# Cumulative sums of the gates placed first in their gaps of a recurrent attention kernel

## The edit

In the lists of pieces by gap, the second sum of each gate pair and the sums of the other gate are put in front of the V half, or of the two `wo` halves, of their gap. What each gap holds stays the same.

```diff
     if c % 2 == 0:
-        gaps = [gk, gc + cum[0][0:1], [v[0], cum[0][1]], [v[1], cum[1][0]], wo + cum[1][1:2],
+        gaps = [gk, gc + cum[0][0:1], [cum[0][1], v[0]], [cum[1][0], v[1]], cum[1][1:2] + wo,
                 q[0:2] + col, q[2:3], q[3:4]]
     else:
-        gaps = [k[0:2], k[2:4], gk, [gc[0], cum[0][0], gc[1], cum[0][1]], [v[0], cum[1][0]],
-                [v[1], cum[1][1]], wo[0:1] + col, wo[1:2]]
+        gaps = [k[0:2], k[2:4], gk, [gc[0], cum[0][0], gc[1], cum[0][1]], [cum[1][0], v[0]],
+                [cum[1][1], v[1]], wo[0:1] + col, wo[1:2]]
```

## The program it belongs to

```python
xn = layernorm(x)
q, k, v = xn @ W_q, xn @ W_k, xn @ W_v                     # per head
aK = sigmoid(xn @ Wg_K + bg_K); aC = sigmoid(xn @ Wg_C + bg_C)
# for each token t:
C_prev = aC[..., None] * C
G = aK[..., None] * G + k[..., :, None] * einsum('bhk,bhkv->bhv', k, C_prev)[..., None, :]
S = aK[..., :, None] * aK[..., None, :] * S + k[..., :, None] * k[..., None, :]
C = C_prev + q[..., :, None] * v[..., None, :]
o = einsum('bhk,bhkv->bhv', q, einsum('bhij,bhjv->bhiv', S, C) - G)
# and at the end
y = x + o @ W_o + (gelu(xn @ ternary(W1).T + b1) @ ternary(W2).T + b2)
```

## Where the time went without the edit

| what | value |
|---|---|
| median of 3 runs | 2011.06 us (2009.2 to 2013.29) |
| span of the profiled execution, slowest core | 2004.7 us (all cores: 1993.7 to 2004.7); this execution is not one of the three and has no other time on record |
| TensorE matmul busy, whole span | 1875.6 us, 94% |
| ScalarE busy, whole span | 885.1 us, 44% |
| VectorE busy, whole span | 810.4 us, 40% |
| TensorE busy, 500 to 700 us | 186.52 of 200 us |
| ScalarE busy, 500 to 700 us | 122.48 of 200 us |
| TensorE busy, 1250 to 2004 us | 748.55 of 754 us |
| mean granted TensorE clock | 0.990 to 0.993 of full speed |

### Profiler output for the unedited kernel

The page is one execution under the profiler, slowest core; times in us unless marked ns, Lnnn a source line. Parts: engine busy times, 40 slices in busy tenths (PEclk is TensorE's granted clock), DMA queues, the critical chain, the costliest instruction groups (busy, mean ns, idle before and its releaser), DMA issues.

```text
span 2004.7 us, 45718 instructions; the slowest of 8 cores (1993.7 to 2004.7 us)
## 1 busy us (share of the span) xinstructions
PE 1875.6 (94%) x17920; PEld 1230.7 (61%) x18096; DVE 810.4 (40%) x1435; ACT 885.1 (44%) x1672; POOL 42.5 (2%) x43
## 2 busy tenths in 40 slices
PE   3689999999999999989999999999999999999999
PEld 1456556665666556655665766676676666666774
DVE  1256556565577677677755221111111110111110
ACT  3255665666566666566655422233332222223330
POOL 1000000000000000000000000000000000000000
PEclk8899999999999999999999999999999999999999
DMA  9954455445545665666559960111111111011111
GB/s 170 187 134 134 130 143 130 120 128 138 154 122 142 182 183 163 161 158 171 136 106 157 166 179 27 61 64 43 64 64 64 64 64 63 33 54 64 43 53 42
DMA packets 227847, 223.41 MB, mean 111 GB/s; under 512 B 172564, under 2 KB 172724, under 8 KB 227640
## 3 DMA queue, kind: packets, MB, share of 16 engines
q1 hardware_dynamic: 221256, 207.38, 38.6%
q0 software_dynamic: 6384, 13.11, 4.1%
HBM read 142.33 MB, written 49.28 MB: 96 GB/s over the span
## 4 chain that ended last, share of the span: by engine, by line
PE 76%; DMA 5%; issue 4%; ACT 4%; SPq 4%; another core or an unknown queue 3%; DVE 2%; ACTq 0%; DVEq 0%
PE pD L565 13%; PE pD L761 11%; PE pB L743 10%; PE pU L743 10%; PE pD L546 8%; PE pS L761 5%; PE pT L761 5%; PE pD L596 5%; DMA wstage<-w 2%; SPq L270 2%; ACT e_scr L803 1%; DMA Kt<-IAKp 1%; ACT V_tm L797 1%; PE pD L574 1%
## 5 line engine op out<-in xcount | busy, mean ns | idle before, releaser
L904 ACT ACTIVATE h_fm<-pU,b_sb 128x256 bf16<-128x256 f32 x240 | 113.5, 473 | 482.6 <-PE pU L743 482.6
L743 PE MATMUL pU<-xn_fm,W1T 128*128 128x256 bf16 x1920 | 229.2, 273 | 1.9 <-ACT h_fm L904 1.9
L743 PE MATMUL pB<-xn_fm,W1T 128*128 128x256 bf16 x1920 | 229.2, 273 | 0.0
L743 PEld LDWEIGHTS pU<-xn_fm,W1T 128*128 128x128 bf16 x1920 | 187.8, 98 | 27.1 <-issue 2.2
L743 PEld LDWEIGHTS pB<-xn_fm,W1T 128*128 128x128 bf16 x1920 | 187.9, 98 | 21.7
L904 ACT ACTIVATE h_fm<-pB,b_sb 128x256 bf16<-128x256 f32 x240 | 113.5, 474 | 95.2 <-PE pB L743 95.2
L803 ACT ACTIVATE e_scr<-pD 128x512 f32<-128x512 f32 x128 | 76.2, 596 | 153.1 <-PE pD L565 152.5
L1120 DVE TENSOR_TENSOR outB_sb<-pT,xB_sb 128x512 f32<-128x512 f32 x16 | 11.1, 691 | 322.4 <-PE pT L761 322.4
L565 PE MATMUL pD<-wgc_sb,xn_fm 128*128 128x512 bf16 x511 | 129.3, 398 | 5.3 <-issue 2.9
L959 DVE TENSOR_TENSOR M_sb<-pU,consts_s 128x512 bf16<-128x512 f32 x128 | 82.4, 685 | 127.4 <-PE pU L654 127.4
L565 PE MATMUL pD<-wv_sb,xn_fm 128*128 128x512 bf16 x465 | 113.0, 379 | 19.6 <-ACT V_tm L797 16.7
(11 more groups left out here) (137 smaller groups left out, 2910.3 us busy)
## 6 DMA issues: line engine op xcount, KB each, us to landing
wstage<-w SPq DMA_DIRECT2D x128, 512.0 KB, 4.8
x_sb<-x SPq DMA_DIRECT2D x32, 512.0 KB, 4.4
xB_sb<-x SPq DMA_DIRECT2D x32, 512.0 KB, 4.7
y<-outB_sb SPq DMA_DIRECT2D x32, 512.0 KB, 2.9
ypart<-out_sb SPq DMA_DIRECT2D x32, 256.0 KB, 3.8
w1scr<-wout SPq DMA_DIRECT2D x32, 256.0 KB, 5.1
w2scr<-wout SPq DMA_DIRECT2D x32, 256.0 KB, 4.8
yp_sb<-ypart SPq DMA_DIRECT2D x32, 256.0 KB, 5.2
```

Of the source, the lines that this page charges most:

```text
L743: mm = e.matmul(f1_banks[fc % 4][:, 0:256], w1_piece(fc, k), xn_fm[t % 2][:, 256 * k:256 * (k + 1)], start=(k == 0), stop=(k == 7), skip_g ...
L904: e.activation(h_fm[p % 2][:, 256 * fc:256 * (fc + 1)], f1_banks[fc % 4][:, 0:256], AF.Gelu, bias=b1_sb[:, fc:fc + 1]).then_inc(s_h, 1)
```

## Timing with the edit

Slower: a run takes 1.6% more time than it did.

The kernel with the new order takes 2043.76 us (median of 4 runs, 2039.99 to 2044.81); the kernel before took 2010.13 us beside it. The medians are 33.6 us apart. The ratio over the runs, which is not the quotient of the two medians (1.0167), is 1.0157, 95% interval 1.0136 to 1.0179. In some executions of any of these kernels the cores of a die have a lower clock throughout and take longer; medians in this document leave out the executions so lengthened, and means over several executions leave out the dies with such cores.

What follows compares the result with a forecast made beforehand. The prediction took TensorE as the bound in the first 1,200 us, idling for PSUM banks that ScalarE evicts. Odd chunks' 16 us plus even chunks' 13 us made 29 us, 2040 us; with some absorbed it said 2037 us, range 2020 to 2050.

Steps and rivals of the forecast that it cites:

- the bound that the prediction named: First 1,200 us: TensorE, idling where a dense piece waits for ScalarE to evict the piece two places earlier from its PSUM bank.
- the waits were put at 29 us: First 1,200 us: 16 us lost in odd chunks and 13 us in even ones, giving 2040 us.
- an allowance of 3 us: Whole kernel: forecast lowered from 2040 to 2037 us because some loss should be absorbed where ScalarE is less behind.
- The prediction named both: Odd chunks: second gate sum waits for spC's softplus (ends 598.49), V for its bank's exponentials (end 599.46).
- 1.1 us lost in each of 15: Odd chunks: net loss from the later V start after what is given back, 16 us in all.
- 2.1 us less 0.4 and about 0.5: Odd chunks: V starts 2.1 us later; the sum done ahead returns 0.4, old waits on V's eviction and IAKp about half.
- 0.8 us in each of 16: Even chunks: net loss from V, the next sum and V's second half waiting on ScalarE, 13 us in all.
- its three waits: Even chunks: V for the first sum's bank (0.6 us), next sum until 624.1, V's second half until 624.7.
- Some should be absorbed: Chunks where ScalarE is less behind than in the two examined: part of the loss vanishes, 2040 us becoming 2037.
- Getting the exponentials earlier wins nothing: First 1,200 us: no gain from earlier exponentials, since TensorE does not wait for VectorE's products of them.

## Looking back

### Why the prediction was right, and where it was off

The direction was right, and so was the bound that the prediction named: in this stage TensorE waits for its PSUM banks, and so for the order of work in ScalarE's queue. The size, 2037 us said and 2043.76 us measured, inside 2020 to 2050, is in part luck: the waits were put at 29 us before an allowance of 3 us and came to about 22, and 10 to 13 us of lost clock, which the prediction had at nothing, filled the gap. Point by point:

- **The main cause.** The first sum of the second gate now directly follows the second sum of the first gate. In ScalarE's queue a softplus (1.15 us) and two exponentials (0.6 us each, started 0.5 us apart) stand between, and V's first half can't have its bank before they are through. In the odd chunks V started 2.9 us after step a instead of 0.7 us. This swap alone, in an otherwise old kernel, made the time 1.1% longer (2034.1 us beside 2009.7 us); both swaps of the odd chunks 1.2%; those of the even chunks 0.3%.
- **V is held by its bank, not by the softplus as such.** The prediction named both, and the bank as the one that ends last. With the wait for the softplus taken away in the odd chunks, 14.2 us of waits on it vanished, V's wait for the exponentials grew by 14.1 us, V started 2.87 us after step a in both kernels, and the ratio stayed, 1.0170 against 1.0157.
- **Odd chunks, "1.1 us lost in each of 15".** (The terms given, 2.1 us less 0.4 and about 0.5, make 1.2.) The waits were sized about right, the chunk was not. An odd chunk became 1.84 us longer. Of that, about 0.9 us is half clock (26.0 us more of it per core, all in odd chunks; half of it is lost, 13.0 us, or 0.9 us for each of 15 chunks), the rest, 0.9 us, is what the new order costs at full clock.
- **The missing term: TensorE's clock.** The prediction had no term for it; this is the step that failed. In about half of the odd chunks (49 of 104) the clock falls at V's start, behind two pauses of 1.30 and 0.59 us, and in one such stretch at 1.2 GHz eight matmuls of V take 3.00 us and not 1.89. The mean granted clock fell from 0.9913 to 0.9851, 13 us; over all executions the lost clock grew from 20.1 to 30.7 us, 10.6 us. When five extra matmuls per odd chunk filled most of the longer pause, with V's waits unchanged (15.6 against 15.1 us), the clock was back at 0.9909 and the mean span of the cores 9.9 us shorter. The Trainium skill, "TensorE: Matmul & The Clock Gate", section "HAM oscillation — how this bites in real kernels", puts the penalty at the throttled time times 1 - 1.2/2.4; by that rule, 26.0 us more at half clock cost 13.0 us, an estimate. The runs bear it out roughly: with the pause filled, 22.6 us less at half clock, 11.3 us by the rule, went with a mean span 9.9 us shorter. The same page of the Trainium skill, under "A second HAM failure mode: psum-queue depth-cycling", describes, for one kernel, short idle spells between groups of matmuls that cycle through PSUM banks as frequent enough to make the clock oscillate. The trace agrees as far as it goes: on core 1 after there are 10 stretches at half clock between 200 and 1150 us, all in odd chunks, and on the same core before there is one.
- **Even chunks, "0.8 us in each of 16".** Oversized: 0.52 us. Two of its three waits came, both shorter: V's first half waits 0.49 us (0.6 said) for the first sum's exponentials, the next sum 0.30 us behind step d (by the prediction's times about 0.6). The third, V's second half for one more eviction, did not show in the chunk traced: that half starts at 637.51, as the sum before it ends, and the eviction had ended at 637.37. What was left out is an old wait that disappears: the output projection used to wait for the eviction of V's second half (5.8 us in 13 times on core 1 between 150 and 1100 us), and now a sum stands between them. The listed waits of an even chunk thus hardly grew (its idle time from 1.04 to 1.06 us), and where within the chunk its 0.52 us arise stays open.
- **"Some should be absorbed", 2040 down to 2037 us.** This step has no support. It expected chunks in which ScalarE is less behind and the new waits do not open; but V's new wait stands in every chunk (23 times on core 1 from 300 to 1100 us, up to 0.6 us), and that for the softplus in every odd one. That the order cost 22 us at full clock and not 29 lies mostly in the even chunks (8 us for 13, against 14 for 16 in the odd ones). Nor do the two halves of the change relieve each other: measured alone, 24.0 and 9.6 us at the start of the second stage, they add up to the 33.5 us of the whole.
- **The sum as measured:** 0.9 us in 15 odd chunks and 0.52 us in 16 even ones, 22 us, and 13 us of clock make 35 us, against 33.6 us.
- **Getting the exponentials earlier wins nothing** held: no wait of TensorE on VectorE's products of them appears or disappears among the large ones.

### What to carry to other kernels

With two banks in turn, a piece costs TensorE its matmuls and the engine that empties it its evictions, and a new order must be judged in the second queue as well: pieces that are short to compute and long to evict are better placed between long ones than next to each other, as the old order here had them. When a profile blames a wait, follow the next one too; here the dearest new wait, on the softplus, was free, since the bank behind it came no earlier. And look at the granted clock of the stretch that follows a pause of TensorE: here it cost about as much again as the order itself in the odd chunks. A forecast that lands in its range can still be two errors of opposite sign, so compare term by term.

### What the runs showed of the hardware

The clock fell after pauses that looked harmless, and not each time: at V's start in 49 of 104 odd chunks. The kernel before also stops TensorE in most odd chunks, for its gate piece (17.3 us in 14 times on core 1 from 150 to 1100 us, 1.2 us each, up to 2.9), and yet spends only 4.7 us per core at half clock; with 1.30 and 0.59 us more of pause a few microseconds later, it is 30.7 us. That one uninterrupted pause of 1.73 us costs as much clock as the two shorter ones (31.1 us against 30.7 us) was not expected either, nor that 75 extra matmuls per core, whose results are thrown away, make the kernel shorter. The number of falls differs between cores that run the same program: mean clocks from 0.982 to 0.990 in one execution go with spans from 2042.9 to 2021.2 us, and the slowest core sets the time.
